# The two far passes of a graph network: stores on three queues at another distance, one-hots between the additions, four PSUM buffers

### Which function is being tuned?

```python
msgs = attention[:, None] * h[src]                          # layer 0
output = jax.ops.segment_sum(msgs, dst, num_segments=N_NODES)
...
msum = jax.ops.segment_sum(m, dst, num_segments=N)          # layer 1
```

### Which lines change?

In both far passes a group's stores are spread: SP issues slot 0, ACT slot 1, and POOL slots 2 and 3 (on a semaphore of their own). A store stands five groups behind the load ahead of it, and waits for its own slot's sum alone. PSUM has four buffers in place of two, and a group's matmuls wait for the sums of four groups earlier. VectorE takes up the sums two groups behind the one-hots, and makes one one-hot and one addition in turn; the unweighted pass makes its one-hots with four operations in place of one. The trip count is written in another form and has the same value here.

```diff
@@ setup: trip count @@
-                    link(nc.vector.tensor_scalar(ti[:, 0:1], xend[0:1, NB - 1:NB], -1.0, 32.0, ALU.add, ALU.max))
+                    link(nc.vector.tensor_scalar(ti[:, 0:1], xend[0:1, NB - 1:NB], -17.0, 16.0, ALU.add, ALU.max))
...
@@ -1156,9 +1156,10 @@
                 rows = [sb(f"rowsf{t}{q}", [P, K, D]) for q in range(4)]
                 oh = [sb(f"ohf{t}{q}", [P, K, P]) for q in range(4)]
                 acc = [sb(f"accf{t}{q}", [P, K, P]) for q in range(4)]
-                psA = [ctx.enter_context(nc.psum_tensor(f"psAf{t}{u}", [P, K, P], F32)) for u in range(2)]
+                psA = [ctx.enter_context(nc.psum_tensor(f"psAf{t}{q}", [P, K, P], F32)) for q in range(4)]
                 f_rows = [sem(f"f_rows{t}{q}") for q in range(4)]
                 f_st = [sem(f"f_st{t}{q}") for q in range(4)]
+                f_sw = [sem(f"f_sw{t}{q}") for q in range(4)]
                 f_oh = sem(f"f_oh{t}")
                 f_agg = sem(f"f_agg{t}")
                 f_init = sem(f"f_init{t}")
@@ -1166,7 +1167,7 @@
 
                 def trip(eng):
 
-                    return eng.value_load(trips[0:1, 0:1], min_val=2, max_val=NX // 16 - 1) + 1
+                    return eng.value_load(trips[0:1, 0:1], min_val=1, max_val=NX // 16 - 2) + 2
 
                 def load_rows(eng, kind, i, q, ks):
                     g, _, _ = before(i, q, 0, 4)
@@ -1175,12 +1176,12 @@
                     for k, start in zip(ks, starts):
                         eng.dma_start(rows[q][:, k, :], table[bass.ds(start, P), :]).then_inc(f_rows[q], 16)
 
-                def store_sums(eng, kind, i, q, ks):
-                    g3, q3, _ = before(i, q, 3, 4)
-                    places = places_of(eng, kind, K * g3 + (NB + ks[0]), len(ks))
-                    held(eng, f_sum, K * g3 + K)
+                def store_sums(eng, kind, stored, i, q, ks):
+                    g5, q5, _ = before(i, q, 5, 4)
+                    places = places_of(eng, kind, K * g5 + (NB + ks[0]), len(ks))
                     for k, place in zip(ks, places):
-                        eng.dma_start(part[bass.ds(place, 1)].rearrange("x p d -> (x p) d"), acc[q3][:, k, :]).then_inc(f_st[q3], 16)
+                        held(eng, f_sum, K * g5 + (k + 1))
+                        eng.dma_start(part[bass.ds(place, 1)].rearrange("x p d -> (x p) d"), acc[q5][:, k, :]).then_inc(stored[q5], 16)
 
                 with nc.Block() as block:
                     @block.sync
@@ -1188,32 +1189,40 @@
                         def emit(i, q, live):
                             if live(0):
                                 load_rows(sp, mybir.EngineType.SP, i, q, (0, 1))
-                            if live(3):
-                                store_sums(sp, mybir.EngineType.SP, i, q, (0, 1))
-                        n = trip(sp)
-                        pipelined(sp, emit, n, 2, 4)
-                        for q in range(4):
-                            held(sp, f_st[q], 64 * n)
+                            if live(5):
+                                store_sums(sp, mybir.EngineType.SP, f_st, i, q, (0,))
+                        pipelined(sp, emit, trip(sp), 2, 4)
 
                     @block.scalar
                     def _(act):
                         def emit(i, q, live):
                             if live(0):
                                 load_rows(act, mybir.EngineType.Activation, i, q, (2, 3))
-                            if live(3):
-                                store_sums(act, mybir.EngineType.Activation, i, q, (2, 3))
+                            if live(5):
+                                store_sums(act, mybir.EngineType.Activation, f_st, i, q, (1,))
                         pipelined(act, emit, trip(act), 2, 4)
+
+                    @block.gpsimd
+                    def _(pool):
+                        def emit(i, q, live):
+                            if live(5):
+                                store_sums(pool, mybir.EngineType.Pool, f_sw, i, q, (2, 3))
+                        n = trip(pool)
+                        pipelined(pool, emit, n, 2, 4)
+                        for q in range(4):
+                            held(pool, f_st[q], 32 * n)
+                            held(pool, f_sw[q], 32 * n)
 
                     @block.tensor
                     def _(pe):
                         def emit(i, q, live):
                             g, _, turn = before(i, q, 0, 4)
                             if live(0):
-                                past(pe, f_sum, K * (g - 1))
-                                pe.wait_ge(f_oh, g + 1)
+                                past(pe, f_sum, K * (g - 3))
+                                pe.wait_ge(f_oh, K * g + K)
                                 pe.wait_ge(f_rows[q], 16 * K * turn)
                                 for k in range(K):
-                                    ins = nc.tensor.matmul(psA[q % 2][:, k, :], rows[q][:, k, :], oh[q][:, k, :], start=True, stop=True)
+                                    ins = nc.tensor.matmul(psA[q][:, k, :], rows[q][:, k, :], oh[q][:, k, :], start=True, stop=True)
                                 ins.then_inc(f_agg, 1)
                         pipelined(pe, emit, trip(pe), 2, 4)
 
@@ -1224,28 +1233,27 @@
 
                         def emit(i, q, live):
                             g, _, _ = before(i, q, 0, 4)
-                            g1, q1, turn1 = before(i, q, 1, 4)
+                            g2, q2, turn2 = before(i, q, 2, 4)
                             if live(0):
                                 past(dve, f_agg, g - 3)
-                                if weighted:
-                                    for k in range(K):
-                                        s = bass.ds(K * g + (k + NB), 1)
-                                        ins = nc.vector.tensor_scalar(oh[q][:, k, :], iota_f[:, :], dloc[:, s], wgt[:, s], ALU.is_equal,
-                                                                      ALU.mult)
-                                else:
-                                    ins = nc.vector.tensor_tensor(
-                                        oh[q][:, :, :], by_four(iota_f),
-                                        dloc[:, bass.ds(K * g + NB, K)].rearrange("p (k o) -> p k o", o=1).to_broadcast([P, K, P]),
-                                        ALU.is_equal)
-                                ins.then_inc(f_oh, 1)
-                            if live(1):
-                                dve.wait_ge(f_agg, g1 + 1)
-                                past(dve, f_st[q1], 64 * (turn1 - 1))
-                                for k in range(K):
-                                    forerunner = acc[q1][:, k - 1, :] if k else acc[(q1 - 1) % 4][:, K - 1, :]
-                                    past(dve, f_sum, K * g1 + k)
-                                    nc.vector.scalar_tensor_tensor(acc[q1][:, k, :], forerunner,
-                                                                   same[:, bass.ds(K * g1 + k, 1)], psA[q1 % 2][:, k, :],
+                            if live(2):
+                                dve.wait_ge(f_agg, g2 + 1)
+                                past(dve, f_st[q2], 32 * (turn2 - 1))
+                                past(dve, f_sw[q2], 32 * (turn2 - 1))
+                            for k in range(K):
+                                if live(0):
+                                    s = bass.ds(K * g + (k + NB), 1)
+                                    if weighted:
+                                        nc.vector.tensor_scalar(oh[q][:, k, :], iota_f[:, :], dloc[:, s], wgt[:, s], ALU.is_equal,
+                                                                ALU.mult).then_inc(f_oh, 1)
+                                    else:
+                                        nc.vector.tensor_scalar(oh[q][:, k, :], iota_f[:, :], dloc[:, s], None,
+                                                                ALU.is_equal).then_inc(f_oh, 1)
+                                if live(2):
+                                    forerunner = acc[q2][:, k - 1, :] if k else acc[(q2 - 1) % 4][:, K - 1, :]
+                                    past(dve, f_sum, K * g2 + k)
+                                    nc.vector.scalar_tensor_tensor(acc[q2][:, k, :], forerunner,
+                                                                   same[:, bass.ds(K * g2 + k, 1)], psA[q2][:, k, :],
                                                                    ALU.mult, ALU.add).then_inc(f_sum, 1)
                         pipelined(dve, emit, trip(dve), 2, 4)
             end_section()
```

### What did one profiled run look like?

The page is one execution under the profiler, slowest core; times in us unless marked ns, Lnnn a source line. Parts: engine busy times, 40 slices in busy tenths (PEclk is TensorE's granted clock), DMA queues, the critical chain, the costliest instruction groups (busy, mean ns, idle before and its releaser), DMA issues. The chain is left out here.

```text
span 3066.5 us, 59306 instructions
## 1 busy us (share of the span) xinstructions
PE 2560.5 (84%) x13912; PEld 1852.5 (60%) x13912; DVE 1640.8 (54%) x6065; ACT 1130.3 (37%) x2563; POOL 1571.4 (51%) x1602
## 2 busy tenths in 40 slices
PE   1178888887548888859999999999955799999997
PEld 1066666677438888855555555555544577777775
DVE  5466666744656666642222222222255488888886
ACT  0077777730004555542222222222200255555554
POOL 0377777720003522137777777777300266666666
PEclk6588898875559999989999999999955899999998
DMA  9277777753449999974444444444344666666664
GB/s 345 80 200 207 212 208 206 207 152 109 138 129 295 340 322 319 317 242 118 130 130 130 130 130 126 128 126 127 92 136 138 175 198 199 201 199 199 202 200 136
DMA packets 687620, 565.44 MB, mean 184 GB/s; under 512 B 67695, under 2 KB 561625, under 8 KB 687508
## 3 DMA queue, kind: packets, MB, share of 16 engines
q1 hardware_dynamic: 548468, 360.14, 40.2%
q0 software_dynamic: 46016, 103.71, 12.8%
q10 hardware_dynamic: 93024, 100.18, 9.5%
HBM read 359.72 MB, written 204.03 MB: 184 GB/s over the span
## 5 line engine op out<-in xcount | busy, mean ns | idle before, releaser
L1539 POOL DMA_INDIRECT got<-part,idx_h x643 | 610.4, 949 | 213.8 <-issue 186.7
L804 POOL DMA_INDIRECT xx<-in_x,idx_t x392 | 376.4, 960 | 139.7 <-issue 116.4
L1616 DVE TENSOR_TENSOR mb<-psM,b2B 128x512 f32<-128x512 f32 x98 | 67.8, 692 | 623.8 <-PE psM L1574 623.8
L1369 POOL DMA_INDIRECT dst<-part,idx_h x141 | 133.6, 948 | 471.0 <-ACT ho L1404 431.0
L1596 ACT ACTIVATE G<-psH,b1c 128x512 f32<-128x512 f32 x196 | 134.7, 687 | 479.0 <-PE psH L1568 479.0
L832 ACT ACTIVATE hh<-xx,nmr,rstd 128x128 f32<-128x128 f32 x784 | 311.0, 479 | 0.3 <-issue 0.2
L1216 PE MATMUL psAf<-ohf,rowsf 128*128 128x128 f32 x704 | 178.0, 435 | 155.9 <-DMA rowsf<-m_rows 75.8
L1771 ACT ACTIVATE z<-v,nmr,rstd 128x128 f32<-128x128 f32 x392 | 161.5, 482 | 283.8 <-DVE nmr L1798 283.8
L1216 PEld LDWEIGHTS psAf<-ohf,rowsf 128*128 128x128 f32 x704 | 154.9, 325 | 178.9 <-issue 122.1
L865 DVE BATCH_NORM_STATS2 stat<-xx 128x6 f32<-128x128 f32 x784 | 160.2, 277 | 165.4 <-issue 110.3
L1700 POOL TENSOR_TENSOR h<-hb,b4B 128x512 f32<-128x512 f32 x98 | 123.4, 1259 | 220.8 <-issue 218.5
(11 more groups left out here) (273 smaller groups left out, 5270.0 us busy)
## 6 DMA issues: line engine op xcount, KB each, us to landing
pt<-part SPq DMA_DIRECT2D x196, 256.0 KB
part<-ztile SPq DMA_DIRECT2D x7, 3584.0 KB
xx<-in_x SPq DMA_DIRECT2D x98, 256.0 KB
db<-local_rows SPq DMA_DIRECT2D x98, 256.0 KB
h_rows<-hh SPq DMA_DIRECT2D x98, 256.0 KB, 2.8
rows<-h_rows SPq DMA_DIRECT2D x392, 64.0 KB
x<-in_x SPq DMA_DIRECT2D x98, 256.0 KB
x1b<-xo ACTq DMA_DIRECT2D x98, 256.0 KB
```

The lines of the kernel that those rows point to most:

```text
L804: nc.gpsimd.indirect_dma_start(out=xx[g % 8][:, 4 + j, :], out_offset=None, in_=x[:, :], in_offset=bass.IndirectOffsetOnAxis(ap=idx_t[:, g ...
L1539: nc.gpsimd.indirect_dma_start(out=got[g % 4][:, c, j, :], out_offset=None, in_=h1[:, :], in_offset=bass.IndirectOffsetOnAxis(ap=idx_h[:, ...
```

### How long did it take before?

| what | value |
|---|---|
| time, median of 3 runs (lowest to highest) | 3070.36 us (3067.91 to 3070.39) |
| profiled execution: its time, its span | 3068.22 us, 3066.5 us |
| matmuls of the first pass start, last addition starts | 749.0 us, 909.0 us |
| matmuls of the second pass, last addition ends by | 2226 us to 2395 us |
| 750 to 920 us: PE, VectorE, ACT, POOL busy | 88.0, 106.2, 0.0, 0.0 us of 170 |
| 750 to 920 us: granted TensorE clock, DMA share, rate | 0.51, 0.48, 136 GB/s |
| one store issue on SP, median | 356 ns |

### Did it help?

The edit saved 1.7% of the run time.

The changed kernel takes 3020.05 us (median of 4 runs, 3012.97 to 3025.67) against 3070.38 us before: a ratio of 0.9833, 95% interval 0.9813 to 0.9853. The profiled execution took 3012.97 us, its span is 3011.2 us, 55.3 us under the span before; it was the fastest of the four.

The account below looks back on a forecast made before the run. SP's and ACT's instruction streams were taken to bound the far passes: about 0.57 us in some 40 groups, twice, is 46 us; less about 3 us for drains gives 43 us, so 3027 us, 8 times in 10 between 3008 and 3050.

Parts of the forecast that it names:

- The main cause: Far passes: bound by the instruction streams of SP and ACT; a group should take SP about 3.2 us, from 3.78.
- A group was to fall by about 0.57 us: SP's stream in the far passes: one store issue and one address read fewer, about 0.57 us less a group.
- a gap shortened by one address: SP's gap of 1.00 us before its stores: reads one address fewer after the change; no separate size stated.
- 46 had been forecast: Both far passes: about 0.57 us saved in each of some 40 groups, twice, 46 us before the drains.
- The two drains: End of each far pass: drain a store step or two longer, about 3 us lost for both.
- the feared limit: POOL in the far passes: at 4.2 us a group it sets the pace, about 3104 us; chance of slower 0.09.
- the 0.81: POOL's two stores a group: 0.81 us each, with a gap of about 1 us some 2.7 us, under SP's.
- 2.9 us a group: VectorE in the far passes: at worst stays at 2.9 us a group, in the unweighted pass too.
- waits that hardly end last: Far passes: four PSUM buffers and the stores' longer distance only loosen such waits; no gain counted for them.

### Why was the prediction right?

**The forecast was 3027 us, between 3008 and 3050; the kernel took 3020.05 us.** The main cause is the one forecast: in the far passes SP and ACT hardly ever wait (before, SP waited for an addition once a pass, for 0.4 and 0.5 us), so the length of their instruction stream is the length of a group. The change takes one of four transfer issues and one of four addresses to read off each of them, and a group went from about 3.75 to 3.00 us in the median. Spreading the stores alone, with nothing else of the change, took the kernel from 3069.36 to 3033.26 us; everything else of the change without the spread made it 3095.21 us; and one extra read of 0.28 us on SP with its register operations, with all transfers unchanged, made a group 0.46 to 0.51 us longer and the kernel 31.5 us slower than the change, 3051.53 us. The last of these shows that the stream of SP still sets the pace after the change.

**A group was to fall by about 0.57 us; it fell by about 0.75.** The direction was right and the read was undersized: a gap shortened by one address was put at a few hundredths, and reading one address instead of two took 278 ns instead of 477. With the 0.54 us of the issue (0.90 to 0.36) that makes 0.74 us. The Trainium skill, in the table of latencies of "DMA: Bandwidth & Descriptors" (section Latency and other measured facts), gives about 600 ns as the least that a register load takes. The rows here do not agree: 278 ns for one address and 477 to 555 for two (medians before and after the change), and the measurement decides.

**The first groups brought some more.** With stores five groups behind, six groups of loads go out before the first store instead of four, two groups at about 1.5 us instead of 3.0: some 3 us a pass. From the first to the last pair of loads the passes became 34.5 and 31.8 us shorter, 66.3 in all, where 46 had been forecast.

**The two drains were put at 3 us together; they cost about 15.** The forecast counted a store step or two. It missed that POOL, once it has issued stores, flushes its work at the end of the pass while all other engines wait for it: 7.25 us a pass, after the last store has landed. Without stores on POOL the same instruction took 34 to 46 ns, and with one store a group instead of two 3.65 us. So 66.3 less 15.1 is 51.2 us in the profiled execution, against 50.3 between the medians and 43 in the forecast. The gain was put 20 us too low and the drains 12 us too low; these errors partly cancelled, and that the total came within 7 us is partly luck.

**POOL was the feared limit, at 4.2 us a group, and is not one.** It issues a store in 0.54 us, not the 0.81 that was taken over from the stores of the last stage, and spent much of the pass waiting for sums (1.99 us before one store). **VectorE** was allowed 2.9 us a group and needs 2.14: an addition and a one-hot in turn take 0.51 us, where four additions in a row took 0.45 each (1.79) and four one-hots 0.28 each (1.11). It gained a new wait, for a store to land (1.12 and 0.83 us before two groups of the first pass), that costs nothing while SP's stream is longer.

**The longer distance, the PSUM buffers and the alternation were forecast to loosen waits that hardly end last.** By themselves they gained nothing: with all stores on SP and ACT the kernel took 3095.21 us, against 3069.36. On top of the spread they are worth some 13 us (3033.26 to 3020.05), and not by a wait of SP. About 6 us of it, an estimate from the rows, are the two further groups of loads ahead of the first store in each pass. Groups were also slightly shorter, 3.00 and 3.01 us against 3.07 and 3.17 with the spread alone, and SP's read of the loads' addresses took 555 ns in the median against 643. Which part of the change shortens them was not tested.

The Trainium skill, in "Perfetto Trace Analysis" (section DMA Optimizations), advises to balance transfers over sync, scalar and GpSimd if the generation of descriptors is the limit. This case agrees, with two additions: the address reads between the transfers belong to the issuing engine's load as well (about 1.0 of SP's 3.78 us were reads, 542 and 477 ns), and POOL's share came with a drain of 0.08 us a store.

### What carries over to other kernels?

Where a loop's transfers are issued from registers, add up the stream of each issuing engine, issues and address reads alike, before looking at bandwidth: here the DMA engines were half idle (a share of 0.48) while SP and ACT had no free moment. Where an engine that only issues shows no waits, as here, an issue or read taken off it is gained in full, but only when all such engines are relieved alike: with ACT left at four issues the kernel took 3087.75 us. How far the stores stand behind the loads also sets how many groups of loads go out unhindered at the start. Before stores go to POOL, count the flush at the end of the stage, where nothing runs beside it.

### What had not been expected of the hardware

- POOL's drain at the end of the pass went with the number of transfers that it had issued there: 7.25 us for 88 stores, 3.65 us for 44, within a few nanoseconds in both passes, though it begins after the last store has landed. The rule is not general: at the end of the last stage of this kernel, after 98 larger stores, the drain took 1.2 us.
- The same read of two addresses by SP took 542, 555, 643 and 734 ns in the median in four kernels that differ in when SP and ACT issue. In one kernel it went with how close ACT made the same read: in the second pass with all stores on SP and ACT, it took 732 ns while the two started within 0.11 us of each other, and 563 ns once they were 0.38 us or more apart. This was seen in the trace and not brought about by an edit.
